# On-chip transfers of turned probabilities, a permuted order of keys, and queries loaded three tiles ahead

## The edit

The scratch tensor in DRAM goes. A chunk's transposed blocks are moved straight from `probs` to `pt_raw` in four transfers on the chip, each from 32 source partitions with four rows of 1 KB to 128 partitions. That lays keys down in another order, so the keys' second projection writes its columns permuted. `pt_raw` has four places in place of two; `pt_hi` and `pt_lo` have three in place of four, chunk 3 using the place of chunk 0. The chunks are split in the order 1, 0, 2, and chunk 3 is split a step later, after the first context of its tile. A query tile is loaded three tiles ahead, its high part is made before that of chunk 2, and its low part after the second copy of scores of the next step. `probs` is free once the chunk has landed in `pt_raw`, where before it was free once stored.

```diff
-        pt_raw = sb("pt_raw", [P, 2, NQ, KT, QUAD])
-        pt_lo = sb("pt_lo", [P, NCH, KT, P], F32R)
-        pt_hi = sb("pt_hi", [P, NCH, KT, P], F32R)
+        pt_raw = sb("pt_raw", [P, NCH, NQ, KT, QUAD])
+        pt_lo = sb("pt_lo", [P, NCH - 1, KT, P], F32R)
+        pt_hi = sb("pt_hi", [P, NCH - 1, KT, P], F32R)
...
-        probs_dram = nc.dram_tensor("probs_scratch", (2, NCH, NQ, P, KT * QUAD), F32, kind="Internal").ap()
...
+        def place(c):
+            return c % (NCH - 1)
+
+
+        def split_before(c):
+            return (1, 0, 2, 3).index(c)
...
-                    pool.wait_ge(pt_hi_done, t * NCH + c + 1)
-                    nc.gpsimd.tensor_tensor(pt_lo[:, c].rearrange("p m (a j) -> p m a j", a=NQ),
-                                            pt_raw[:, c % 2].rearrange("p a m j -> p m a j"),
-                                            pt_hi[:, c].bitcast(F32).rearrange("p m (a j) -> p m a j", a=NQ),
+                    pool.wait_ge(pt_hi_done, t * NCH + split_before(c) + 1)
+                    nc.gpsimd.tensor_tensor(pt_lo[:, place(c)].rearrange("p m (a j) -> p m a j", a=NQ),
+                                            pt_raw[:, c].rearrange("p a m j -> p m a j"),
+                                            pt_hi[:, place(c)].bitcast(F32).rearrange("p m (a j) -> p m a j", a=NQ),
                                             ALU.subtract)\
                         .then_inc(pt_split, 1)
 
             def step(b, blk, i):
 
                 t = (b * NBLK + blk) * TPB + i
-                pt_low(t + 1, range(NCH))
+                pt_low(t, (3,))
+                pt_low(t + 1, (1, 0, 2))
...
-            def store_turned(t, parity, c):
+            def move_turned(t, c):
                 sp.wait_ge(turned, START + t * NCH + c + 1)
-                sp.dma_start(probs_dram[parity, c].rearrange("r p f -> p r f"),
-                             probs[:, c].rearrange("p (r f) -> p r f", r=NQ)).then_inc(turn_stored[c], 16)
-
-            def load_turned(t, parity, c):
-                sp.wait_ge(pt_split, START + t * NCH + c - 1)
                 sp.sem_inc(raw_free, 1)
-                sp.wait_ge(turn_stored[c], START + t * 16 + 16)
-                for r in range(NQ):
-                    sp.dma_start(pt_raw[r * QUAD:(r + 1) * QUAD, c % 2].rearrange("i a m j -> i a (m j)"),
-                                 probs_dram[parity, c, r].rearrange("(a i) f -> i a f", i=QUAD))\
+                sp.wait_ge(pt_split, START + t * NCH - NCH + split_before(c) + 1)
+                for a in range(NQ):
+
+                    sp.dma_start(pt_raw[:, c, a].rearrange("p m j -> p (m j)"),
+                                 probs[a * QUAD:(a + 1) * QUAD, c].rearrange("j (r f) -> j r f", r=NQ))\
                         .then_inc(pt_in[c], 16)
 
-            def turn_tile(t, parity, outs):
-
-                store_turned(t, parity, 0)
-                store_turned(t, parity, 1)
-                store_turned(t, parity, 2)
-                load_turned(t, parity, 0)
+            def turn_tile(t, queries, outs):
+
+                move_turned(t, 0)
+                queries()
+                move_turned(t, 1)
                 outs(0)
-                store_turned(t, parity, 3)
-                load_turned(t, parity, 1)
                 outs(1)
-                load_turned(t, parity, 2)
-                load_turned(t, parity, 3)
+                move_turned(t, 2)
+                move_turned(t, 3)
                 outs(2)
                 outs(3)
...
-                if not last or i < TPB - 2:
-                    sp.wait_ge(q_split, t0 + i + 1)
-                    load_q(b, blk * TPB + i + 2, i % 2)
-                if not last or i < TPB - 1:
-                    turn_tile(t0 + i + 1, (i + 1) % 2, lambda co: None)
+                if not last:
+                    turn_tile(t0 + i + 1, lambda: load_q(b, blk * TPB + i + 3, (i + 1) % 2), lambda co: None)
+                elif i < TPB - 1:
+                    turn_tile(t0 + i + 1, lambda: None, lambda co: None)
...
-                    relu(NO + oc, k2_ready, k2_out, results(b, n, oc) + 1, aff[:, KG2 + oc:KG2 + oc + 1],
-                         aff[:, KB2 + oc:KB2 + oc + 1])
+
+                    act.wait_ge(k2_ready, results(b, n, oc) + 1)
+                    nc.scalar.activation(lin[:, NO + oc].rearrange("p (m r j) -> p m j r", r=NQ, j=QUAD),
+                                         ps[:, NO + oc].rearrange("p (m j r) -> p m j r", r=NQ, j=QUAD), ACT.Relu,
+                                         bias=aff[:, KB2 + oc:KB2 + oc + 1], scale=aff[:, KG2 + oc:KG2 + oc + 1])\
+                        .then_inc(k2_out, 1)
...
             def pt_high(t, c):
-                act.wait_ge(pt_in[c], t * (16 * NQ) + 16 * NQ)
-                act.wait_ge(pv_done, START + t * NCH - NCH + c + 1)
-                nc.scalar.copy(pt_hi[:, c].rearrange("p m (a j) -> p m a j", a=NQ),
-                               pt_raw[:, c % 2].rearrange("p a m j -> p m a j")).then_inc(pt_hi_done, 1)
+                act.wait_ge(pt_in[c], START + t * (16 * NQ) + 16 * NQ)
+                act.wait_ge(pv_done, START + t * NCH + (0, c + 1 - NCH, c + 1 - NCH, 1)[c])
+                nc.scalar.copy(pt_hi[:, place(c)].rearrange("p m (a j) -> p m a j", a=NQ),
+                               pt_raw[:, c].rearrange("p a m j -> p m a j")).then_inc(pt_hi_done, 1)
 
             def ctx_part_out(t, parity):
                 act.wait_ge(pv_done, START + t * NCH + NCH)
@@ -659,36 +660,42 @@
                 t = g * TPB + i
                 if not first:
                     ct_high(t - 1, g * NC, i - 1)
-                for c in range(NCH):
-                    exponential(t + 1, (i + 1) % 2, c)
-                if not last or i < TPB - 2:
-                    q_high(i % 2, g * (TPB // 2) + i // 2 + 1, t * NJ + NJ)
+                exponential(t + 1, (i + 1) % 2, 0)
+                exponential(t + 1, (i + 1) % 2, 1)
+                pt_high(t, 3)
+                exponential(t + 1, (i + 1) % 2, 2)
+                exponential(t + 1, (i + 1) % 2, 3)
+                pt_high(t + 1, 1)
+                ctx_part_out(t, i % 2)
                 pt_high(t + 1, 0)
-                ctx_part_out(t, i % 2)
-                for c in range(1, NCH):
-                    pt_high(t + 1, c)
+                if not last:
+                    q_high((i + 1) % 2, g * (TPB // 2) + (i + 3) // 2, (t + 2) * NJ)
+                pt_high(t + 1, 2)
...
-                pe.wait_ge(pt_split, START + t * NCH + c + 1)
+                pe.wait_ge(pt_split, START + t * NCH + max(c, 1) + 1)
                 bank = ps[:, CTX_BANK + parity]
                 for k in range(KT):
                     m = c * KT + k
-                    nc.tensor.matmul(bank, pt_hi[:, c, k], v_hl[:, m], start=(m == 0), stop=False)
-                    last = nc.tensor.matmul(bank[:, 0:TC], pt_lo[:, c, k], v_hl[:, m, 0:TC],
+                    nc.tensor.matmul(bank, pt_hi[:, place(c), k], v_hl[:, m], start=(m == 0), stop=False)
+                    last = nc.tensor.matmul(bank[:, 0:TC], pt_lo[:, place(c), k], v_hl[:, m, 0:TC],
...
-                    dve.wait_ge(turn_stored[j // 2 + 1], START + t * 16)
+                    dve.wait_ge(pt_in[j // 2 + 1], START + t * (16 * NQ))
...
+                    if j == 1 and (not last or i < TPB - 2):
+                        q_low(t + 2, i % 2)
                 row_max(t + 1, parity)
                 if not first:
                     ct_low(t - 1, (i - 1) % TPB)
                 turn(t + 1)
                 row_inverse(t + 1, parity)
-                if not last or i < TPB - 2:
-                    q_low(t + 2, i % 2)
```

More of the change, by code:

```diff
@@ L199, in build @@
         turned, pt_hi_done, pt_split, pv_done = sem("turned"), sem("pt_hi_done"), sem("pt_split"), sem("pv_done")
-        turn_stored = [sem(f"turn_stored{c}") for c in range(NCH)]
         pt_in = [sem(f"pt_in{c}") for c in range(NCH)]
@@ L236, in _ @@
             for s in (xl_ready, q1_ready, q2_ready, q1_out, q2_out, h_split, k_split, v_read, v_split,
-                      q_stored, scores_ready, scores_copied, max_ready, probs_ready, turned, *turn_stored,
+                      q_stored, scores_ready, scores_copied, max_ready, probs_ready, turned, *pt_in,
                       pt_split, pv_done, inv_ready, part_ready, ctx_ready, ct_ready, ct_split, o_ready, o_relu, y_ready,
@@ L296, in step @@
                 t = (b * NBLK + blk) * TPB + i
-                pt_low(t + 1, range(NCH))
+                pt_low(t, (3,))
+                pt_low(t + 1, (1, 0, 2))
             def step_project(b, blk):
                 g = b * NBLK + blk
+                pt_low(g * TPB, (3,))
                 add_residual(g - 1, 0)
                 add_residual(g - 1, 1)
-                pt_low(g * TPB + 1, range(NCH - 1))
+                pt_low(g * TPB + 1, (1, 0))
                 add_residual(g - 1, 2)
+                pt_low(g * TPB + 1, (2,))
                 add_residual(g - 1, 3)
```

(32 more changed lines are left out.)

## The program it belongs to

```python
x = x + attention_block(group_norm(x, 32 groups))

# attention_block, n = 4096 pixels, proj = 1x1 conv, gain, bias, ReLU
g_vec = mean(softmax(xf, axis=2) * xf, axis=2)
kv_in = concat([broadcast(g_vec), xf], axis=1)
q = proj(proj(xf, q_w1), q_w2); k = proj(proj(kv_in, k_w1), k_w2); v = proj(kv_in, v_w)
sim = einsum('bcn,bcm->bnm', q, k) * 256 ** -0.5
ctx = einsum('bnm,bcm->bcn', softmax(sim, axis=-1), v)
out = proj(ctx, o_w)
```

## Baseline

| what | value |
| --- | --- |
| time, median of 3 runs | 2125.31 us (2123.05 to 2131.66) |
| time of the profiled execution | 2121.05 us |
| its span | 2119.2 us |
| TensorE matmuls busy | 1939.4 us, 92% |
| VectorE busy | 1177.5 us, 56% |
| ScalarE busy | 876.2 us, 41% |
| GpSimd busy | 891.7 us, 42% |
| mean granted TensorE clock | 0.979 |
| DMA | 366.98 MB, 57.6% of 16 engines' span |

### One profiled run, no edit

How to read it: one execution, slowest core, us unless ns; L and a number is a source line. 1 busy time by engine, 2 the same in 40 slices (tenths; PEclk the granted TensorE clock), 3 DMA queues, 4 the chain that set the end, 5 groups by cost and what they waited for, 6 DMA issues and landing times.

```text
span 2119.2 us, 31328 instructions
## 1 busy us (share of the span) xinstructions
PE 1939.4 (92%) x9656; PEld 1624.2 (77%) x9656; DVE 1177.5 (56%) x2244; ACT 876.2 (41%) x1283; POOL 891.7 (42%) x516
## 2 busy tenths in 40 slices
PE   1789989999999999999888998899999999999996
PEld 1678877878787878788667787778788878778785
DVE  7976646555555555554559666454444544454541
ACT  1653334434443444334447433344344444434442
POOL 0336433434444444444444552344444444434443
PEclk9899999999999999999989999999999999999998
DMA  6122156767676767676772232656676676667664
GB/s 226 40 70 69 55 174 193 215 202 212 194 208 197 208 180 221 198 218 201 208 256 78 80 94 74 173 177 204 196 206 201 184 203 186 198 198 208 187 199 134
DMA packets 358315, 366.98 MB, mean 173 GB/s; under 512 B 25601, under 2 KB 324865, under 8 KB 358273
## 3 DMA queue, kind: packets, MB, share of 16 engines
q1 hardware_dynamic: 358272, 366.46, 57.6%
HBM read 206.97 MB, written 159.38 MB: 173 GB/s over the span
## 4 chain that ended last, share of the span: by engine, by line
issue 43%; POOL 26%; PE 13%; DMA 6%; ACT 4%; SPq 3%; DVE 3%; POOLq 1%; ACTq 0%; DVEq 0%
POOL pt_lo L288 22%; PE ps L770 13%; DMA pt_raw<-probs_scratch 4%; SPq L420 3%; POOL y_out L246 2%; ACT probs L625 2%; DVE probs L1100 1%; POOL h_lo L263 1%; POOL w_lo L282 1%; DMA x_img<-in_x_dram 1%; ACT pt_hi L632 1%; ACT y_out L652 0%; SPq L355 0%; DMA w_raw<-in_w_proj_dram 0%; DVE max_part L1298 0%
## 5 line engine op out<-in xcount | busy, mean ns | idle before, releaser
L288 POOL TENSOR_TENSOR pt_lo<-pt_raw,pt_hi 128x1024 fp32r<-128x1024 f32 x256 | 613.5, 2396 | 878.8 <-ACT pt_hi L632 878.8
L837 PE MATMUL ps<-v_hl,pt_hi 128*128 128x512 f32 x2048 | 737.0, 402 | 27.3 <-POOL pt_lo L288 27.0
L632 ACT CAST pt_hi<-pt_raw 128x1024 fp32r<-128x1024 f32 x256 | 268.7, 1050 | 927.4 <-DMA pt_raw<-probs_scratch 922.6
L1089 DVE TENSOR_SCALAR_CACHE_REDUCE probs<-ps 128x512 f32<-128x512 f32 x512 | 353.1, 691 | 417.1 <-PE ps L770 409.0
L838 PE MATMUL ps<-v_hl,pt_lo 128*128 128x256 f32 x2048 | 576.8, 282 | 0.0
L837 PEld LDWEIGHTS ps<-v_hl,pt_hi 128*128 128x128 f32 x2048 | 387.3, 189 | 123.1 <-issue 20.5
L770 PE MATMUL ps<-k_hi,q_hi 128*128 128x512 f32 x1024 | 406.3, 397 | 51.4 <-DVE q_lo L1132 44.4
L770 PE MATMUL ps<-k_hi,q_lo 128*128 128x512 f32 x1024 | 402.6, 393 | 0.0
L770 PE MATMUL ps<-k_lo,q_hi 128*128 128x512 f32 x1024 | 402.2, 393 | 0.0
L838 PEld LDWEIGHTS ps<-v_hl,pt_lo 128*128 128x128 f32 x2048 | 389.9, 190 | 0.6
L1100 DVE STREAM_TRANSPOSE probs<-probs 128x1024 f32<-128x1024 f32 x256 | 318.9, 1246 | 83.2 <-ACT probs L625 63.0
(11 more groups left out here) (128 smaller groups left out, 2117.2 us busy)
## 6 DMA issues: line engine op xcount, KB each, us to landing
probs_scratch<-probs SPq DMA_DIRECT2D x256, 512.0 KB, 3.7
pt_raw<-probs_scratch SPq DMA_DIRECT2D x1024, 128.0 KB, 3.5
x_res<-in_x_dram SPq DMA_DIRECT2D x96, 256.0 KB, 3.4
x_img<-in_x_dram SPq DMA_DIRECT2D x16, 1024.0 KB, 11.9
out_dram<-y_out SPq DMA_DIRECT2D x64, 256.0 KB, 2.6
x_blk<-in_x_dram SPq DMA_DIRECT2D x28, 512.0 KB, 3.8
q_scratch<-lin SPq DMA_DIRECT2D x32, 256.0 KB, 2.0
q_raw<-q_scratch SPq DMA_DIRECT2D x64, 128.0 KB, 2.9
```

The lines of the kernel that those rows point to most:

```text
L288: nc.gpsimd.tensor_tensor(pt_lo[:, c].rearrange("p m (a j) -> p m a j", a=NQ), pt_raw[:, c % 2].rearrange("p a m j -> p m a j"), pt_hi[:, ...
L632: nc.scalar.copy(pt_hi[:, c].rearrange("p m (a j) -> p m a j", a=NQ), pt_raw[:, c % 2].rearrange("p a m j -> p m a j")).then_inc(pt_hi_don ...
L837: nc.tensor.matmul(bank, pt_hi[:, c, k], v_hl[:, m], start=(m == 0), stop=False)
L1089: nc.vector.tensor_scalar(score_cols(j), ps[:, S_BANK + j % RING_S], SCALE, None, ALU.mult, ALU.max, accum_out=blk_max[:, j:j + 1]).then_i ...
```

## On the chip

New time over old: 0.9564, so faster.

| kernel | median us | range | span of the profiled execution |
| --- | --- | --- | --- |
| before | 2127.11 | 2123.05 to 2131.66 (4 runs) | 2119.2 |
| changed | 2034.14 | 2032.18 to 2037.15 (4 runs) | 2035.4 |

The ratio is 0.9564, with a 95% interval from 0.9538 to 0.9589: about 93 us less.

A forecast was written before the change was run, and what follows sets the result against it. TensorE was taken as the bound in attention, with short stops. From 2125 us, 44 for the queries' low part and 5 for the turned probabilities gave 2076, with small gains at other waits 2074 us; range 2046 to 2106 us.

The forecast's parts named there:

- TensorE as the bound of the attention stage: Attention stage: TensorE was said to run tile after tile with short stops, so it is the bound there.
- the late low part of the queries: Queued behind VectorE's four transposes, it stops TensorE; made a tile earlier, nearly all of 44.4 us in 30 waits goes.
- the deferral of chunk 3: ScalarE: the last chunk's high part moves behind the next two exponentials, helping nearly all of the 44.4 us go.
- The 5 us for the turned probabilities: TensorE's 27.0 us of waits for their low part, mostly pipeline filling at each image's start: 5 us counted as gain.
- a direct transfer costs less than the round trip: At each image's start the direct transfer saves time, but the first context needs two chunks: 5 us counted.
- The estimate that the deferred chunk 3 would be split about 1.8 us before TensorE wants it: Each tile: chunks 1 and 0 split over 4 us before TensorE wants them, deferred chunk 3 about 1.8 us before.
- The feared slower case: On-chip transfers landing 5 us later hold `probs`; TensorE waits about 3 us in 64 tiles: about 2273 us; slower, 0.09.

## Review

### Why the prediction was wrong

The main cause of the measured outcome is the ring of dependences through the transfers. Before, one turn of it (first exponential of a tile, transposes, store to DRAM, loads, with GpSimd's low parts of chunks 0 and 1 between them because `pt_raw` has two places, high part of chunk 3, first exponential of the next tile) took 24.5 us, and TensorE needs 22.4 us for a tile. With the direct transfers put alone into the kernel before, the ring needs about 21 us at most, TensorE sets the pace, and the kernel took 2034.71 us, against 2034.14 us with the whole change. Less traffic as such is not needed for it: with as many bytes through DRAM as before, 366.98 MB, but with four raw places and chunk 3 deferred, TensorE never stopped in the steady part either (2049.63 us).

- The direction was right: faster, with TensorE as the bound of the attention stage.
- The step that failed is the one that took the late low part of the queries, for which TensorE waited 44.4 us, for the loss: the change takes it out of its late place, "so nearly all of the 44.4 us should go". The 44.4 us went, but not for that reason. With this part alone in the kernel before the time rose by 1.9%, to 2163.16 us, as q_lo then stood among the copies of scores and waited 167.6 us for its high part, which ScalarE held behind a cast; with it taken out of the changed kernel the time stayed at 2034.68 us. The row that names q_lo as the releaser names the last link only; the ring behind it made the transposes late, and q_lo with them. The prediction told the chain once through (late transfer, late cast of chunk 3, late exponentials, late transposes, late q_lo), but did not close it from tile to tile and compare its 24.5 us with the 22.4 us of TensorE. It also counted on the deferral of chunk 3, which does act on the ring; no run has that part alone.
- The size missed as well: 2074 us with 2046 to 2106 us was said, and 2034.14 us measured. The loss was taken from the wait rows, 44.4 us, and 5 us for the rest. The steady parts (from an image's third tile of scores to its last) alone gave back 69.3 us, while TensorE's waits in them add up to about 51 us: 41 us for q_lo, 7 us for ct_lo. One stop was shown as 1.86 us idle, while its tile took 24.67 us up to it where the changed kernel takes 22.4 us: the matmuls just after a stop also start later than usual (2.13 us lay between the starts across the stop, then 0.33 us where 0.23 us is usual). If every one of the 42 stops for q_lo and ct_lo cost these 0.4 us more than its idle time, an estimate from this one, that is another 17 us, and 68 of the 69.3 us are told. The waits for ct_lo over the whole run, 9.0 us in 16 stops, fell to 1.8 us in the changed kernel and with the direct transfers alone.
- The 5 us for the turned probabilities were put at the filling of an image. The fills did not move (43.2 to 43.4 us, 43.3 to 42.8 us). The gain lay at the other edge: from the last scores of an image to what follows, 63.0 to 54.0 us and 62.6 to 58.1 us, 13.5 us together, where the last contexts had waited for their chunks.
- That a direct transfer costs less than the round trip was right in kind and not carried into the sum: it takes 2.7 us to land, where a store (3.7 us) and a load (3.5 us) stood one behind the other. From first exponential to first cast 11.9 us became 7.4 us. Before, the first load went out 5.9 us after the first exponential, with the direct transfers alone the first transfer 2.7 us after it. In between the store of chunk 0 had to land, and SyncE had to issue the stores of chunks 1 and 2, which wait for their transposes; both took until about the same moment, and no run separates them. The Trainium skill, "DMA: Bandwidth & Descriptors", under "Anatomy of one DMA — SWDGE (gpsimd) path", has each transfer pay a fixed part of about 2 us, most of it for the confirmation of the write; its fit is for transfers issued from GpSimd, and these are issued from SyncE. By that rule a chain of two pays it twice, and the traces agree in kind: these 4.5 us were saved.
- The estimate that the deferred chunk 3 would be split about 1.8 us before TensorE wants it held: in a tile of the changed kernel its low part is done at 817.96 us and TensorE takes it up at 819.72 us, 1.8 us later.
- The feared slower case, transfers on the chip that land 5 us later, did not come. Its mechanism, copies of scores held because `probs` is not free, is real: with the direct transfers alone the copies already waited 204.3 us for landings, without stopping TensorE in the steady part, and with stores kept behind the direct transfers, VectorE waited 548.7 us for them and the whole gain was gone (2135.09 us).

What the deferred chunk 3 and the four raw places do: with the transfers left on the way through DRAM, and the queries in their old place, they reach 2049.63 us, with TensorE never idle in the steady part. So the ring can be brought under TensorE's work without direct transfers, and in the change the two ways add nothing to each other in the steady part. The 15 us between this run and that with the direct transfers alone are at the fills and ends. How the four raw places and the deferral share their effect was not measured. The traces speak for the four raw places: with two, the loads of chunks 2 and 3 waited for GpSimd's low parts, 322.6 us in 128 waits before, and with four there was no such wait. The store of that run was also cheaper than that of before (2.9 us to land against 3.7 us), so a part of its effect may be the store's.

### What to carry to other kernels

When a busy engine stops at the same place in every tile, compare its own work in a tile with the distance between the same instruction of a neighbouring engine in two tiles: if that distance is longer, and the neighbour does not wait for the busy engine itself, a ring sets the pace, and moving the link that the wait row names can make things worse. Follow the ring through every engine and buffer in it, and shorten it or take a link out; once it is shorter than the busy engine's work, further slack is worth nothing. Before moving an instruction earlier in an in-order queue, ask what its own input waits for, because everything behind it now waits as well.

### What the runs showed of the hardware

- The subtraction for q_lo on VectorE took 0.43 us where GpSimd was idle (median 0.426 us before), and 2.39 us when it began at 871.32 beside GpSimd's subtraction, which ran from 871.07 to 873.44, in the kernel before with the queries moved early. It ended at 873.71, just after GpSimd's. In that kernel its median was 2.394 us. The Trainium skill, "SBUF — State Buffer", under "SBUF: two separate sides", says that VectorE with two SBUF inputs and GpSimd share a pair of ports as an exclusive lock, held for the whole instruction. By that rule VectorE had to wait until GpSimd ended, and the trace agrees: it came free only then.
- With four raw places, 366.98 MB through DRAM and 232.74 MB by direct transfers gave the same steady part (689.3 us), with 0.64 and 0.49 of the DMA engines' time in the window.
- A direct transfer from 32 source partitions to 128 landed after 2.7 us, and after 2.8 us with 134 MB of stores beside it.
- In the tile shown a load from DRAM was not slower than a direct transfer when no store ran beside it. Before, the last four loads of the tile were issued from 861.95 to 863.68 us and the cast that waited for them began at 866.22 us, 2.5 us later; with the direct transfers alone the last four were issued until 827.09 us and the cast began at 829.67 us, 2.6 us later. The first four loads before, with stores in flight, were issued until 851.37 us and their cast began at 854.79 us, 3.4 us later. The medians of 3.5 us and 2.7 us to landing hide this; that the stores slowed the loads was not tested by itself.
